# Spreading the first attention's queries by head dimension: one 2 MB load a block, and late inputs loaded ahead of it

## The chip, the core and the metric

The kernel runs on one core of a Trainium2 chip. The metric is the device time of one execution in microseconds. A core has TensorE (PE, with its weight loads PEld), VectorE (DVE), ScalarE (ACT), GpSimd (POOL) and SyncE (SP), which here only issues DMAs and waits. The core has 16 DMA engines.

## What is computed

The reference is two transformer layers on x of 4 x 512 x 128. Each layer is an attention and a mixture of experts with one expert a token, both with modulated layer norms and gated residuals. The change touches the first attention alone, which has 16 heads of 8 dimensions and a learned table of relative positions on the key side and on the value side:

```python
Q = (x @ Wq.T + bq).reshape(B, L, H, dk).transpose(0, 2, 1, 3)
K = (x @ Wk.T + bk).reshape(B, L, H, dk).transpose(0, 2, 1, 3)
rel_k = relative_k[rel_pos]                       # (L, L, dk)
scores = jnp.einsum('bhld,bhrd->bhlr', Q, K) * scale
scores = scores + jnp.einsum('bhld,lrd->bhlr', Q, rel_k)
attn = jax.nn.softmax(scores, axis=-1)
out = jnp.einsum('bhlr,bhrd->bhld', attn, V)
out = out + jnp.einsum('bhlr,lrd->bhld', attn, rel_v)
```

## The kernel before

**Setup.** x, the weights `wT` and the key table `rel_f` are loaded first on SP's queue (L356 to L358); constants come on ScalarE's queue. VectorE and ScalarE normalize x, TensorE turns it (L1196), and ScalarE writes it modulated to `h_all` (L1032). Then `product` makes four products for the queries of the first 128 positions (L1229) and sixteen for all keys (L1232). Each product's rows are cut into a high and a low half in 16 bits: ScalarE writes the high half (L1052 for q, L1049 for k), VectorE the rest (`low_half`, L635 for q, L631 for k). A quad of heads, 32 rows of the weights, stands four times in the 128 partitions: the queries have their high half in partitions 0 to 31 and their low half in 64 to 95. Before the change a row inside such 32 is head-in-quad times 8 plus dimension.

**Blocks and steps.** Queries are worked on in four blocks (`lb`) of 128 positions. A block has 16 groups of 8 positions (`k`), a group 4 steps (one for each batch), so there are 256 steps, and TensorE goes through them in pairs. For each step it makes the relative scores (L1255, stationary `q2st`, moving `rel_k`), the content scores on top (L1262, stationary `qst`, moving `k4`); VectorE takes the maximum (L659), ScalarE the exponential (L1063); four steps later TensorE turns the probabilities (L1196), VectorE (L654) or ScalarE (L1070) keeps them, and TensorE sums the relative values (L1291) and the values (L1310). The order of all this is written out by hand. The queries of the next block are produced at steps 17, 30, 34 and 46 of a block (`PREP_AT`).

**The stationary operands.** GpSimd makes both for each group, one group ahead of TensorE. `qst` (L457) is q4 times the mask `m_h4`. `q2st` (L461) comes from `q2`, in which every query value stands in 8 copies (`QG`), one for each position of a group, so that one matmul over 128 partitions can use 8 shifted copies of the key table at once; the mask `m_query` picks the copy. For the first group of a block GpSimd waits for the DMA that filled `q2` (semaphore `s_q2`). TensorE waits for `st_ready`, which q2st's instruction counts up. `q2` and `q4` have two halves, used by blocks in turn.

**How the copies are made.** SP's `spread_queries(lb)` waits for the queries (`pr_done`), stores the two halves of q4 to `query_halves` in DRAM (L364, two DMAs of 128 KB), waits for both, and loads them into `q2` (L373, two DMAs of 1 MB). On the DRAM side a row of (half, dimension) has 4 heads x 16 x 128 values, 16 KB. Each load takes 64 partitions: the outermost loop of its pattern is the copy (8, with a step of zero), then the dimension (8), then 16 KB in a piece. A partition is 64 x half + 8 x copy + dimension. `q_rows` is written with the heads outermost on the DRAM side. In block 0 the load also waits for the first norms, since x lies in q2's space; from block 2 on it waits for the half of q2 to be free.

**Late inputs.** After `spread_queries(0)` SP issues seven loads that are needed later: three bias rows, the router's bias and weights, the relative value table `rel_v` (a row of 28 KB to each partition, 3.5 MB), and `pick_lane` (0.5 MB), L391 to L396. Then it serves the other blocks, with `move_relative` between them.

Of the kernel before, what the change touches and what calls it, by code (L numbers as in the profile page):

```python
# [29 lines left out]
F16 = mybir.dt.float16  # L30
ALU = mybir.AluOpType
# [3 lines left out]
P = 128  # L35
B, L, D = 4, 512, 128
NT = B * L // P
CT = L // P
H, DK = 16, 8
HQ, H4 = 4, 4  # L40
QG = 8
# [4 lines left out]
XW = NDELTA - (QG - 1)  # L46
YW = NDELTA - (P - 1)
# [25 lines left out]
NLB = L // LB  # L73
# [48 lines left out]
def adaln_kernel(nc: bass.Bass, t: dict, out: bass.AP):  # L122
    with ExitStack() as ctx:
        def sb(name, shape, dt=F32):
            return ctx.enter_context(nc.sbuf_tensor(name, shape, dt))
# [4 lines left out]
        def bc(ap, shape):  # L130
            return ap.broadcast_to(shape)
# [15 lines left out]
        cst_h = sb("cst_h", [P, 2 * P + H4 + QG], F16)  # L147
        ones, strict = cst_h[:, 0:P], cst_h[:, P:2 * P]
        m_h4, m_query = cst_h[:, 2 * P:2 * P + H4], cst_h[:, 2 * P + H4:2 * P + H4 + QG]
        vec = sb("vec", [P, P])  # L150
# [8 lines left out]
        rel_k = sb("rel_k", [P, 2, XW], F16)  # L159
        rel_v = sb("rel_v", [P, YW, DK])  # L160
        brow = sb("brow", [P, 3, P])
        rb_row = sb("rb_row", [P, E1])
        rw = sb("rw", [P, 2, EP])
# [13 lines left out]
        q2 = sb("q2", [P, 2, H4, B * HQ, LB], F16)  # L177
# [35 lines left out]
        pick_lane = yT[:, :, :].rearrange("p u l -> p (u l)").rearrange("p (l m) -> p l m", l=QG)  # L213
# [63 lines left out]
        q_rows = nc.dram_tensor("query_halves", [NLB, 2, DK, H4, B * HQ * LB], F16).ap()  # L277
# [76 lines left out]
        def _(sp):  # L354
# [3 lines left out]
            sp.dma_start(rel_f, t["rel_k"]).then_inc(s_relk, 16)  # L358
            def spread_queries(lb):

                u = lb % 2
                sp.wait_ge(pr_done, HQ if lb == 0 else NPREP + HQ * lb)
                for a in range(2):
                    sp.dma_start(q_rows[lb, a].rearrange("d h x -> h d x"),  # L364
                                 q4[64 * a:64 * a + 32, u].rearrange("p b q l -> p (b q l)")).then_inc(s_qput, 16)
                sp.wait_ge(s_qput, 32 * (lb + 1))
                if lb == 0:
                    sp.wait_ge(n_norm, B)
                if lb >= 2:
                    sp.wait_ge(st_ready, GLB * (lb - 1))  # L370
                w = H4 * B * HQ * LB
                for a in range(2):
                    sp.dma_start(q2[64 * a:64 * a + 64, u].rearrange("p h x l -> p (h x l)"),  # L373
                                 bass.AP(q_rows.tensor, (2 * lb + a) * DK * w, [[0, QG], [w, DK], [1, w]])).then_inc(s_q2, 16)
# [15 lines left out]
            for n, src in enumerate((t["bv0"], t["bv1"], t["bout"])):  # L390
                sp.dma_start(brow[:, n, :], src.partition_broadcast(P)).then_inc(s_brow, 16)  # L391
            sp.dma_start(rb_row[:, :], t["router_b"].partition_broadcast(P)).then_inc(s_rt, 16)
            sp.dma_start(rw[:, :, :], t["router_w"]).then_inc(s_rt, 16)
            sp.dma_start(rel_v[:, :, :].rearrange("p y d -> p (y d)"),
                         bass.AP(t["rel_v"].tensor, 0, [[DK, P], [1, YW * DK]])).then_inc(s_relv, 16)
            sp.dma_start(pick_lane, t["pick_lane"]).then_inc(s_pick, 16)  # L396
# [4 lines left out]
            sp.wait_ge(s_q2, 16 * 2 * NLB)  # L401
# [41 lines left out]
        def _(pool):  # L443
            x = B * HQ
            shape = [P, x, QG, H4]
            for k in range(NG):
# [7 lines left out]
                if k >= 2:  # L454
# [3 lines left out]
                                   bc(m_h4.unsqueeze(1).unsqueeze(1), shape), ALU.mult)  # L458
                if k % GLB == 0:
                    pool.wait_ge(s_q2, 16 * 2 * (lb + 1))  # L460
# [1082 lines left out]
def constants():  # L1543
# [6 lines left out]
    for lane in range(QG):  # L1550
# [10 lines left out]
    i8 = p // DK % QG  # L1561
    cst_h = np.concatenate([np.ones((P, P)), p[None, :] > p[:, None], (p[:, None] // DK % H4) == np.arange(H4)[None, :],
                            i8[:, None] == QG - 1 - np.arange(QG)[None, :]], 1).astype(np.float16)
# [52 lines left out]
```

## Time and profile before

| | us |
|---|---|
| median of 3 runs | 915.02 (914.73 to 916.17) |
| profiled execution | 911.83 |
| its span | 910.0 |
| PE busy | 718.4 |
| PEld busy | 509.8 |
| DVE busy | 543.0 |
| ACT busy | 401.3 |
| POOL busy | 281.4 |

In forty slices of 22.75 us each (a digit is a tenth of the slice; PEclk is the clock granted to TensorE):

```profile
PE   4739999899998999989999974394069697436992
PEclk9969999999999999999999995597589989657997
DMA  3480002210013100030200041384100003007853
```

The first attention fills the slices up to about 530 us; the experts of the first layer, the second attention and its experts follow. A line number is that of the kernel before. "Idle before" in a row is the time in which that engine had nothing to do just before those instructions, and the arrow names what ended it.

### The profile page before, as it was taken

What the parts mean: (1) busy time and instruction counts of PE and PEld (TensorE: products, weight loads), DVE (VectorE), ACT (ScalarE), POOL (GpSimd) and SP (SyncE); (2) the same over time, 40 slices, a digit from 0 to 9 for tenths busy, and PEclk for the clock granted to TensorE, in tenths of its full rate; (3) what the DMA queues carried; (4) which work ended last, traced back from release to release, by engine and by line L of the source; (5) the groups of instructions that cost most, each with busy time, mean ns of one, the idle gap of its engine ahead of it and who ended that gap; (6) DMA issues with size and microseconds to landing.
All of it is one profiled execution on the core that took longest, in us unless ns stands there. A gap on an engine that the chain in (4) does not pass through costs nothing.

```text
span 910.0 us, 22197 instructions
## 1 busy us (share of the span) xinstructions
PE 718.4 (79%) x8869; PEld 509.8 (56%) x8869; DVE 543.0 (60%) x1273; ACT 401.3 (44%) x951; POOL 281.4 (31%) x260
## 2 busy tenths in 40 slices
PE   4739999899998999989999974394069697436992
PEld 2326666576665766656766644284046365326992
DVE  5607666566765667655667667531576756872554
ACT  3706666555665556645566532142032323203441
POOL 0014333333332333333333200372505242005751
PEclk9969999999999999999999995597589989657997
DMA  3480002210013100030200041384100003007853
GB/s 125 99 188 13 2 1 55 53 26 2 3 36 72 24 3 2 25 83 14 77 2 3 2 145 47 77 197 71 41 0 2 1 0 116 24 24 253 248 157 107
DMA packets 34142, 54.98 MB, mean 60 GB/s; under 512 B 8144, under 2 KB 26576, under 8 KB 33152
## 3 DMA queue, kind: packets, MB, share of 16 engines
q1 hardware_dynamic: 26384, 45.04, 17.7%
q0 software_dynamic: 2912, 5.97, 3.3%
q10 hardware_dynamic: 4752, 2.64, 1.0%
q8 instruction: 69, 1.13, 0.5%
q14 instruction: 25, 0.20, 0.1%
HBM read 44.98 MB, written 8.65 MB: 59 GB/s over the span
## 4 chain that ended last, share of the span: by engine, by line
PE 58%; DMA 15%; DVE 14%; POOL 5%; issue 4%; ACT 2%; SPq 1%; DVEq 0%; ACTq 0%; POOLq 0%
PE banks L1196 13%; PE banks L1255 10%; DMA q<-query_halves 10%; PE banks L1262 6%; PE banks L1310 4%; PE banks L1291 4%; POOL rel_v L479 3%; PE banks L1417 3%; PE banks L1414 2%; PE banks L1427 2%; PE banks L1486 2%; PE banks L1516 2%; PE banks L1229 2%; PE banks L1507 2%; DMA query_halves<-q 2%
## 5 line engine op out<-in xcount | busy, mean ns | idle before, releaser
L659 DVE TENSOR_REDUCE neg_max<-banks 128x1 f32<-128x512 f32 x256 | 175.5, 686 | 178.4 <-PE banks L1262 178.2
L1063 ACT ACTIVATE probs<-banks,neg_max 128x512 f32<-128x512 f32 x256 | 176.1, 688 | 185.3 <-DVE neg_max L659 185.3
L1255 PE MATMUL banks<-rel_k,q2st 128*128 128x512 f16 x512 | 135.2, 387 | 29.5 <-POOL q2st L461 29.5
L457 POOL TENSOR_TENSOR qst<-q,cst_h 128x512 f16<-128x512 f16 x64 | 66.6, 1041 | 277.2 <-PE banks L1262 272.0
L1196 PE MATMUL banks<-cst,probs 128*128 128x128 f32 x1024 | 139.1, 276 | 6.4 <-DVE ring L654 3.3
L1196 PEld LDWEIGHTS banks<-cst,probs 128*128 128x128 f32 x1024 | 120.9, 142 | 36.8 <-issue 10.7
L461 POOL TENSOR_TENSOR q2st<-q,cst_h 128x512 f16<-128x512 f16 x64 | 87.8, 1371 | 53.3 <-DMA q<-query_halves 53.3
L479 POOL DMA_INDIRECT rel_v<-tokens,tok_of x52 | 49.8, 958 | 136.4 <-DVE tok_of L860 62.4
L1255 PEld LDWEIGHTS banks<-rel_k,q2st 128*128 128x128 f16 x512 | 40.0, 98 | 88.6 <-issue 48.3
L654 DVE COPY ring<-banks 128x512 f32<-128x512 f32 x128 | 87.1, 681 | 1.9 <-PE banks L1196 1.8
L1070 ACT COPY ring<-banks 128x512 f32<-128x512 f32 x128 | 74.2, 580 | 22.2 <-PE banks L1196 22.2
L1262 PE MATMUL banks<-k,qst 128*32 128x512 f16 x1024 | 79.6, 386 | 1.4 <-issue 1.4
L1291 PE MATMUL banks<-ring,rel_v 128*16 128x128 f32 x2048 | 78.5, 273 | 0.3 <-DVE ring L654 0.3
L1196 PE MATMUL banks<-cst,x_norm 128*128 128x128 f32 x96 | 23.2, 401 | 62.4 <-DVE x_norm L557 38.5
L1291 PEld LDWEIGHTS banks<-ring,rel_v 128*16 128x16 f32 x2048 | 54.7, 97 | 29.0 <-issue 1.4
L1310 PE MATMUL banks<-ring,v_all 128*32 128x128 f32 x2048 | 67.0, 273 | 0.0
L1310 PEld LDWEIGHTS banks<-ring,v_all 128*32 128x32 f32 x2048 | 56.7, 110 | 0.5 <-issue 0.3
L1196 PEld LDWEIGHTS banks<-cst,x_norm 128*128 128x128 f32 x96 | 16.7, 211 | 67.3 <-DVE x_norm L557 40.8
L1063 ACT ACTIVATION_READ_ACCUMULATOR probs<-banks,neg_max 128x1 f32 x256 | 49.6, 194 | 0.0
L1417 PE MATMUL banks<-k,ring 128*128 128x128 f32 x300 | 45.9, 291 | 0.1
L896 DVE SCALAR_TENSOR_TENSOR q<-banks,ring,q 128x128 f32<-128x128 f32 x92 | 25.9, 345 | 31.1 <-ACT q L1120 31.1
L1120 ACT ACTIVATE q<-banks,ring 128x128 f32<-128x128 f32 x92 | 26.3, 368 | 34.1 <-PE banks L1417 34.1
(200 smaller groups left out, 981.8 us busy)
## 6 DMA issues: line engine op xcount, KB each, us to landing
ring<-in_experts_dram SPq DMA_DIRECT2D x23, 516.0 KB, 4.9
q<-query_halves SPq DMA_DIRECT2D x8, 1024.0 KB
ring<-in_experts_dram SPq DMA_DIRECT2D x29, 129.0 KB, 3.7
rel_v<-in_rel_v_dram SPq DMA_DIRECT2D x1, 3584.0 KB, 33.3
tokens<-x_norm SPq DMA_DIRECT2D x8, 256.0 KB, 2.3
rel_v<-in_w_dram SPq DMA_DIRECT2D x1, 2048.0 KB, 7.7
results_by_expert<-k ACTq DMA_DIRECT2D x29, 64.0 KB, 3.4
ring<-in_w_dram SPq DMA_DIRECT2D x1, 1792.0 KB, 7.2
```

The lines of the kernel that those rows point to most:

```text
L461: pool.tensor_tensor(q2st[:, u], q2[:, lb % 2, :, :, lanes].rearrange("p h x l -> p x l h"), bc(m_query.unsqueeze(1).unsqueeze(3), shape), ...
L479: pool.indirect_dma_start(out=x_row[n][:, j, :], out_offset=None, in_=x_rows, in_offset=bass.IndirectOffsetOnAxis(ap=tok_of[:, j:j + 1], a ...
L654: dve.tensor_copy(p_t[:, slot_of(group_at(s)), :, b, :], W[2 + k % 2].rearrange("p (c m) -> p c m", c=CT)).then_inc(kept_dve, 1)
L659: dve.tensor_reduce(neg_max[:, n % 4:n % 4 + 1], scores_bank(n), AX.X, ALU.max, negate=True).then_inc(max_ready, 1)
L1063: act.activation(probs[:, n % 4, :], scores_bank(n), ACT.Exp, bias=neg_max[:, n % 4:n % 4 + 1], accum_out=row_sum[:, b, g:g + 1]).then_inc ...
L1070: act.copy(p_t[:, slot_of(group_at(s)), :, b, :], W[2 + k % 2].rearrange("p (c m) -> p c m", c=CT)).then_inc(kept_act, 1)
L1196: ins = pe.transpose(dst[:, P * c:P * c + P], src(c), ident[:, :])
L1255: pe.matmul(scores_bank(n), q2st[:, u, HQ * b:HQ * b + HQ].rearrange("p q l h -> p (q l h)"), rel_k[:, half, XW - L - QG * g:XW - QG * g], ...
L1262: ins = pe.matmul(scores_bank(n)[32 * q:32 * q + 32, :], qst[:, s % 2, HQ * b + q].rearrange("p l h -> p (l h)"), k4[:, b, q, :], start=Fa ...
L1291: ins = pe.matmul(W[7][32 * pair:32 * pair + 2 * DK, P * (g % UG):P * (g % UG) + P], rel_v[:, y:y + 2, :].rearrange("p y d -> p (y d)"), c ...
L1310: ins = pe.matmul(W[4][32 * q:32 * q + 32, P * b:P * b + P], v_all[:, CT * b + c, 32 * q:32 * q + 32], p_t[:, lo:lo + UG, c, b, 32 * q:32 ...
L1417: ins = pe.matmul(W[2 * (j % 2)][:, P * f:P * f + P], w1[:, u, P * f:P * f + P], xT[:, j % 2, :], start=True, stop=True)
```

## The change

It has three parts. (1) The rows of the query and key products are permuted, by the host's arrangement of the weights, biases and key table: inside 32 rows a row is now dimension times 4 plus head-in-quad. The mask for qst becomes `m_quad`, for the new order; `m_query` follows it. (2) The stores keep that order on the DRAM side, and the two loads of 1 MB become one load of 2 MB into 128 partitions, whose outermost loop is the row (16, for half and dimension), then the copy (8), then 16 KB in a piece. (3) The seven late loads go ahead of `spread_queries(0)`.

```diff
-        cst_h = sb("cst_h", [P, 2 * P + H4 + QG], F16)
+        cst_h = sb("cst_h", [P, 2 * P + 2 * H4 + QG], F16)
+        m_quad = cst_h[:, 2 * P + H4 + QG:2 * P + 2 * H4 + QG]
...
             sp.dma_start(rel_f, t["rel_k"]).then_inc(s_relk, 16)
+            for n, src in enumerate((t["bv0"], t["bv1"], t["bout"])):
+                sp.dma_start(brow[:, n, :], src.partition_broadcast(P)).then_inc(s_brow, 16)
+            sp.dma_start(rb_row[:, :], t["router_b"].partition_broadcast(P)).then_inc(s_rt, 16)
+            sp.dma_start(rw[:, :, :], t["router_w"]).then_inc(s_rt, 16)
+            sp.dma_start(rel_v[:, :, :].rearrange("p y d -> p (y d)"),
+                         bass.AP(t["rel_v"].tensor, 0, [[DK, P], [1, YW * DK]])).then_inc(s_relv, 16)
+            sp.dma_start(pick_lane, t["pick_lane"]).then_inc(s_pick, 16)
             def spread_queries(lb):
...
                 for a in range(2):
-                    sp.dma_start(q_rows[lb, a].rearrange("d h x -> h d x"),
+                    sp.dma_start(q_rows[lb, a].rearrange("d h x -> (d h) x"),
                                  q4[64 * a:64 * a + 32, u].rearrange("p b q l -> p (b q l)")).then_inc(s_qput, 16)
...
                 w = H4 * B * HQ * LB
-                for a in range(2):
-                    sp.dma_start(q2[64 * a:64 * a + 64, u].rearrange("p h x l -> p (h x l)"),
-                                 bass.AP(q_rows.tensor, (2 * lb + a) * DK * w, [[0, QG], [w, DK], [1, w]])).then_inc(s_q2, 16)
+                sp.dma_start(q2[:, u].rearrange("p h x l -> p (h x l)"),
+                             bass.AP(q_rows.tensor, 2 * lb * DK * w, [[w, 2 * DK], [0, QG], [1, w]])).then_inc(s_q2, 16)
...
             spread_queries(0)
-            for n, src in enumerate((t["bv0"], t["bv1"], t["bout"])):
-                sp.dma_start(brow[:, n, :], src.partition_broadcast(P)).then_inc(s_brow, 16)
-            sp.dma_start(rb_row[:, :], t["router_b"].partition_broadcast(P)).then_inc(s_rt, 16)
-            sp.dma_start(rw[:, :, :], t["router_w"]).then_inc(s_rt, 16)
-            sp.dma_start(rel_v[:, :, :].rearrange("p y d -> p (y d)"),
-                         bass.AP(t["rel_v"].tensor, 0, [[DK, P], [1, YW * DK]])).then_inc(s_relv, 16)
-            sp.dma_start(pick_lane, t["pick_lane"]).then_inc(s_pick, 16)
...
-                                   bc(m_h4.unsqueeze(1).unsqueeze(1), shape), ALU.mult)
+                                   bc(m_quad.unsqueeze(1).unsqueeze(1), shape), ALU.mult)
                 if k % GLB == 0:
-                    pool.wait_ge(s_q2, 16 * 2 * (lb + 1))
+                    pool.wait_ge(s_q2, 16 * (lb + 1))
...
-    i8 = p // DK % QG
+    i8 = p % QG
...
+    by_dim = [a["L0_attn_" + n].reshape(HQ, H4, DK, D).transpose(0, 2, 1, 3).reshape(P, D) for n in ("Wq", "Wk")]
...
-    rel_k = _np.tile(_np.concatenate([table[:, i:i + XW] for i in range(QG)], 0), (2, 1))
+    rel_k = _np.tile(_np.stack([table[:, i:i + XW] for i in range(QG)], 1).reshape(QG * DK, XW), (2, 1))
```

## Rows read from the trace of the kernel before

**Rows 1.** The page's chain that ended last: shares of the span by line.

```profile
PE banks L1196 13%; PE banks L1255 10%; DMA q<-query_halves 10%; PE banks L1262 6%; PE banks L1310 4%; PE banks L1291 4%; POOL rel_v L479 3%; PE banks L1417 3%; PE banks L1414 2%; PE banks L1427 2%; PE banks L1486 2%; PE banks L1516 2%; PE banks L1229 2%; PE banks L1507 2%; DMA query_halves<-q 2%
```

**Rows 2.** Waits of the whole span: who for whom, us in total, times, longest.

```profile
POOL q2st L461 <- DMA q<-query_halves: 53.3, 4, 30.0
...
PE banks L1255 <- POOL q2st L461: 29.5, 4, 20.4
```

**Rows 3.** The chain in order of time, blocks 0 and 1: start us, us, what.

```profile
29.18 3.93 DMA query_halves<-q
...
33.78 25.56 DMA q<-query_halves
...
59.41 1.37 POOL q2st L461
...
60.92 1.86 PE banks L1255 x4
...
150.37 20.91 DMA q<-query_halves
```

**Rows 4.** Timeline, keys' products and their low halves: start us, us, engine, line, operation.

```profile
26.60 13.90 PE L1232 MATMUL banks<-h_all,ring 128*128 128x512 f32 x32
...
28.47 13.63 DVE L631 SCALAR_TENSOR_TENSOR k<-banks,bks,k 128x512 f16<-128x512 f32 x16 [0.19 <-ACT k L1049]
```

**Rows 5.** Timeline of TensorE over the edge from block 0 to block 1.

```profile
167.96 0.61 PE L1262 MATMUL banks<-k,qst 128*32 128x512 f16 x8
...
172.76 1.83 PE L1255 MATMUL banks<-rel_k,q2st 128*128 128x512 f16 x4 [3.75 <-POOL q2st L461]
...
176.23 0.62 PE L1262 MATMUL banks<-k,qst 128*32 128x512 f16 x8
...
179.05 0.61 PE L1262 MATMUL banks<-k,qst 128*32 128x512 f16 x8
```

**Rows 6.** Windows: stretch, length, busy by engine (x instructions), PEclk, DMA share, GB/s.

```profile
155.00:165.00 10.00, 10.00 (x180) 7.16 (x176) 6.71 (x12) 5.93 (x15) 3.38 (x3) 1.00 0.49 107
...
767.00:772.00 5.00, 3.03 (x28) 2.84 (x26) 4.41 (x14) 1.52 (x2) 0.00 (x0) 1.00 0.92 379
...
42.00:43.20 1.20, 0.00 (x0) 0.00 (x0) 0.10 (x1) 0.61 (x1) 0.00 (x0) 0.98 1.51 300
```

**Rows 7.** The page's DMA issues: count, KB each, median us from issue to landing.

```profile
rel_v<-in_rel_v_dram SPq DMA_DIRECT2D x1, 3584.0 KB, 33.3
tokens<-x_norm SPq DMA_DIRECT2D x8, 256.0 KB, 2.3
rel_v<-in_w_dram SPq DMA_DIRECT2D x1, 2048.0 KB, 7.7
```

**Rows 8.** Timeline of TensorE, content scores before and over the edges of blocks 2, 3.

```profile
261.67 0.61 PE L1262 MATMUL banks<-k,qst 128*32 128x512 f16 x8
...
288.85 0.61 PE L1262 MATMUL banks<-k,qst 128*32 128x512 f16 x8
...
295.52 0.62 PE L1262 MATMUL banks<-k,qst 128*32 128x512 f16 x8
...
378.14 0.61 PE L1262 MATMUL banks<-k,qst 128*32 128x512 f16 x8
...
401.63 0.61 PE L1262 MATMUL banks<-k,qst 128*32 128x512 f16 x8
...
413.99 0.61 PE L1262 MATMUL banks<-k,qst 128*32 128x512 f16 x8
```

**Rows 9.** Waits of TensorE from 270 to 289 us.

```profile
PE banks L1196 <- issue: 1.7, 1, 1.7
PE banks L1262 <- issue: 1.4, 1, 1.4
```

**Rows 10.** DMA queues, 268 to 284 us: packets, MB, share of 16 engines.

```profile
q8 instruction: 2, 0.03, 1.1%
```

**Rows 11.** Timeline of SP's queue, one of the seven late loads.

```profile
36.81 0.43 SPq L394 DMA_DIRECT2D rel_v<-in_rel_v_dram x1
```

More of the change, by code:

```diff
@@ L400, in _ @@
             sp.wait_ge(st_ready, GLB * (NLB - 1))
-            sp.wait_ge(s_q2, 16 * 2 * NLB)
+            sp.wait_ge(s_q2, 16 * NLB)
             sp.dma_start(x_tok, t["x"].rearrange("b (c p) d -> p (b c) d", p=P)).then_inc(s_xagain, 16)
@@ L1560, in constants @@
     cst = np.concatenate([np.asarray(parts[k], np.float32) for k in CST], 1)
-    i8 = p // DK % QG
+    i8 = p % QG
     cst_h = np.concatenate([np.ones((P, P)), p[None, :] > p[:, None], (p[:, None] // DK % H4) == np.arange(H4)[None, :],
-                            i8[:, None] == QG - 1 - np.arange(QG)[None, :]], 1).astype(np.float16)
+                            i8[:, None] == QG - 1 - np.arange(QG)[None, :],
+                            (p[:, None] % H4) == np.arange(H4)[None, :]], 1).astype(np.float16)
     return cst, cst_h, pick_lane
@@ L1579 @@
     for at_row, name in ((R_BQ, "bq"), (R_BK, "bk")):
-        rows[at_row:at_row + HQ] = _np.tile(a["L0_attn_" + name].reshape(HQ, 1, 32), (1, 4, 1)).reshape(HQ, P)
-    weights = [a["L0_attn_" + n] for n in ("Wq", "Wk", "Wv", "Wo")] + [a["L1_attn_Wqkv"][P * j:P * j + P] for j in range(3)] + [a["L1_attn_Wout"]]
+        bias = a["L0_attn_" + name].reshape(HQ, H4, DK).transpose(0, 2, 1)
+        rows[at_row:at_row + HQ] = _np.tile(bias.reshape(HQ, 1, 32), (1, 4, 1)).reshape(HQ, P)
+    by_dim = [a["L0_attn_" + n].reshape(HQ, H4, DK, D).transpose(0, 2, 1, 3).reshape(P, D) for n in ("Wq", "Wk")]
+    weights = by_dim + [a["L0_attn_" + n] for n in ("Wv", "Wo")] + [a["L1_attn_Wqkv"][P * j:P * j + P] for j in range(3)] + [a["L1_attn_Wout"]]
     delta = _np.arange(-(L - 1), L) + MAXLEN - 1
```

## The prediction

> **What bounds the kernel now.** I began with the chain that ended last, by line: ahead of everything but two lines of TensorE stands one transfer, the load of q2 from query_halves, at 10% of the span [rows 1]. The waits say who pays. GpSimd stands 53.3 us in four waits before a q2st that needs this load, and TensorE stands 29.5 us in four waits before its relative scores (L1255), which need that q2st [rows 2]. So only a part of the transfer counts, and each of the four blocks has to be read by itself.
>
> Block 0 is fully exposed. The store to query_halves takes 3.93 us, the load 25.56, the q2st 1.37, and TensorE's first L1255 begins at 60.92 [rows 3]. TensorE had ended the keys' products at 40.50, and VectorE ends the keys' low halves at 28.47 + 13.63 = 42.10, which TensorE waits for as well [rows 4]. In blocks 1 to 3 the queries of the next block are stored nine pairs of steps before they are needed (the load of block 1 is under way from 150.37 to 171.28 [rows 3]), and only the tail sticks out. Between such places attention runs at TensorE's own pace: a pair of steps takes 179.05 - 176.23 = 2.82 us from one L1262 to the next [rows 5].
>
> **Why the load is slow.** In ten microseconds of this load the 16 DMA engines are busy for a share of 0.49, at 107 GB/s [rows 6]. I read this as eight engines that never rest and eight that do nothing, each of the eight at 107 / 8 = 13.4 GB/s. The load of the second experts' weights has the same size, 2048 KB, and also a row of 16 KB to each partition. Near it the share is 0.92 at 379 GB/s [rows 6], or 379 / (16 x 0.92) = 26 GB/s for a busy engine, and it lands 7.7 us after its issue [rows 7]. So there are two faults: half of the engines, and half of the pace of each. Before, all eight copies walk through the same 16 KB row together, because the copy is the outermost loop of the access pattern. After, the row is outermost (16 rows) and each row's eight copies follow one another.
>
> The Trainium skill's page "DMA: Bandwidth & Descriptors", section "Why a DMA increments its semaphore by 16 and not by 1", has a DMA run on the largest number of engines, at most 16, that divides the slowest dimension of both sides. By it the loads go from 8 engines to 16, and the stores from 4 (the outer h of the DRAM side) to 16; the share of 0.49 agrees for the load. Its section "Specifications" has about 27 GiB/s for an engine, by which the old load would take about 9 us for its data; the trace has 20.9, so here the measurement decides. If the stores stayed at four engines, the load would land at 40.8 and the first L1255 begin at 42.3, which takes 0.2 us from the sum. By the page's rate the new load would need about 5 us for its data and be hidden too, so the sum would be the same.
>
> **Block 0, part by part.** The stores: two of 128 KB; the nearest row with rows of whole partitions on 16 engines is the 256 KB store of tokens, 2.3 us to landing [rows 7]. Bounds: 2.3 us, and 3.93 as now. I take 2.3, so the stored queries are in DRAM at 29.18 + 2.3 = 31.5. The load: the nearest row is the 7.7 us of the experts' weights, so it lands at 31.5 + 7.7 = 39.2. If an engine keeps its 13.4 GB/s, 2.1 MB on sixteen take 9.8 us, and with 2.2 us before the first byte (7.7 less the 5.5 us of 2.1 MB at 379 GB/s) it lands at 43.5. I take 39.2, as both the number of engines and the common address are what the edit changes. Then q2st ends at 40.6, 1.5 us before VectorE's 42.10, and the first L1255 starts at about 42.15: **18.8 us** earlier. It would wait for VectorE next, not for the load.
>
> The clock: TensorE is idle from 40.50 to 42.15. In the trace it was still granted 0.98 from 42.00 to 43.20 with no matmul since 40.50 [rows 4, 6], so an idle time of 1.65 us keeps the upper level (2.4 GHz). Before, after 20 us of idleness, four L1255 took 1.86 us where 0.97 to 1.04 is usual [rows 3, 5], and the products behind them were slow as well. I count **1.3 us** for it; block 1 below shows 1.7 for the same kind of restart.
>
> **Blocks 1 to 3.** Here I compare L1262 with L1262 over the place. Block 1: 167.96 to 179.05 is 11.09 us for two pairs, which need 5.64: 5.45 too long, of which 3.75 is the idle time before L1255 and the other 1.7 work at half speed [rows 5]. Block 3: 401.63 to 413.99 is 12.36: 6.72 too long. Block 2: 288.85 to 295.52 is 6.67: only 1.03, but there TensorE had been held up earlier. From 261.67 to 288.85 it took 27.18 us for what block 3 does in 401.63 - 378.14 = 23.49, so 3.69 more [rows 8]. Two idle times of 1.7 and 1.4 us there have no releaser but "issue", and the queue that brings instructions fetched twice in this stretch [rows 9, 10]: I read them as fetches that stood behind 16 KB packets. Sum: 5.45 + 1.03 + 3.69 + 6.72 = **16.9 us**. The new load of block 1 would start some 2 us earlier than 150.37, as the stores are shorter, and land at 148.4 + 7.7 = 156, or at 160 at the slow pace of an engine, and L1255 wants it at about 167.5. So the waits go whichever pace holds. What is late next in these places is TensorE itself, at 2.82 us a pair. Fetches can still fall into a load: three loads of 5.5 us on sixteen engines, in place of three of some 20 us on eight. I give back **1.0 us**, between 0 and the 3.7 of now.
>
> **The late inputs.** Seven DMAs move ahead of block 0's stores on SP's queue; 3.5 MB of rel_v is nearly all of it [rows 7]. An issue costs SP 0.43 us [rows 11], so seven end near 7 us, where SP had been idle until 28.31. All that the setup needs (x, the weights, the key table) is issued ahead of them on the same queue. With the other six it is about 4.4 MB, 11.6 us at 379 GB/s; behind the key table, whose turn comes by about 10, they are gone by about 22, ahead of the stores at 28.31. What hides them is the norms and products, where hardly any transfer runs; without this cover they would cost block 0's load the 25.56 - 20.91 = 4.7 us that they cost now [rows 3]. The danger is a fetch of instructions or a table of ScalarE held up between 10 and 22 us: 0 to 2 us. I take 0, as no row shows one, and leave the 2 us to rival 4.
>
> **No cost**: the new mask has the form of the old, so each qst of GpSimd keeps its shape; the permuted columns change no shape on TensorE; one issue less a block saves SP 0.6 us that nobody waits for, now that the load has slack.
>
> **Sum.** 18.8 + 1.3 + 16.9 - 1.0 = 36.0 us. The profiled execution took 911.83 us (span 910.0), so 875.8; the median of the runs is 3.2 above it, and I carry that over: 915.0 - 36.0 = **879.0 us**. All that follows attention moves with its end.
>
> **Rivals.**
> 1. Sixteen engines, each still at 13.4 GB/s, because many readers of one small tensor are slow whatever their order. For it: nothing in the trace shows this tensor read faster. Block 0's load lands at 43.5, q2st ends at 44.9, L1255 loses 2.8 us and the clock's 1.3: 883.1. Blocks 1 to 3 keep their gain. Chance 0.15.
> 2. The edit does not widen the load: eight engines at 13.4, 20.9 us. Block 0 then starts at 31.5 + 20.9 + 1.4 = 53.8, 7.1 less, and blocks 1 to 3 gain the stores' 1.6 us each, 4.8: 903. Against it: only an outermost eight explains 0.49. Chance 0.05. The page's rule above speaks against it too.
> 3. Slower than before: 16 rows lie 16 KB apart, and if all sixteen engines meet in one part of the memory, the tensor gives less than now. The point from which this decides is block 0's wait: 60.92 - 1.4 - 31.5 = 28 us for 2.1 MB, 75 GB/s, against 107 now. At half of now (53 GB/s, 40 us) block 0 costs 12 us more and each later block 40 - 20.9 - 1.6 = 17.5: 65 us, 980. Against it: the weights' load with the same rows reached 379 GB/s. Chance 0.03.
> 4. The moved inputs or the fetches disturb more than I count: setup held up by 2 us and the 3.7 us of fetches still there: 883.7. Chance 0.12.
>
> The forecast has the remaining 0.65, by itself 875 to 882. The range reaches over rivals 1 and 4 and, below, to a further 4 us from blocks whose restarts are cheaper than counted: 873 to 886. A measurement of this kernel can tell about 0.2% from no change, 1.8 us; only rival 3, or a mishap of that size, ends near or above it: faster 0.96, same 0.01, slower 0.03.
>
> **What would show it.** Right: L461's wait for q<-query_halves in block 0 near 10 us and none in the others; the first L1255 at 42.2 with TensorE's idle time before it ended by VectorE; the load at 5 to 6 us of DMA share near 0.9; L1262 to L1262 at 2.82 over the blocks' edges; granted clock 1.00 from 42 to 530. Wrong: L461 still released by the DMA after 41 us (rival 1, 2 or 3, told apart by the share and GB/s of the load), or an idle time on TensorE or ScalarE between 10 and 28 us that was not there (rival 4).

## The result and the profile after

| | before | after |
|---|---|---|
| median, us | 915.22 (914.73 to 916.17) | 888.48 (886.43 to 891.41) |
| ratio, 95% interval | | 0.9709 (0.9678 to 0.9740) |
| profiled execution, its span | 911.83, 910.0 | 891.41, 889.6 |
| POOL's waits for q<-query_halves | 53.3 in four | 14.1 in one |
| PE's waits for q2st | 29.5 in four | 4.5 in one |

The change takes 26.7 us from the median, where the prediction had 36.0; it forecast 879.0 us, and 888.5 were measured, 9.5 more. The page of the kernel after, PE, PEclk and DMA in forty slices of 22.24 us:

```profile
PE   4899999999989999999999852782279696527992
...
PEclk9989999999999999999999965796579899657996
DMA  8500004000040000403000220691000003108853
...
PE banks L1196 16%; PE banks L1255 13%; PE banks L1262 7%; PE banks L1310 6%; PE banks L1291 6%; POOL rel_v L479 3%; PE banks L1417 3%; PE banks L1414 2%; PE banks L1427 2%; PE banks L1486 2%; PE banks L1516 2%; PE banks L1229 2%; PE banks L1507 2%; DMA rel_v<-tokens,tok_of 2%; POOL x_norm L502 2%
...
q<-query_halves SPq DMA_DIRECT2D x4, 2048.0 KB, 13.0
...
rel_v<-in_rel_v_dram SPq DMA_DIRECT2D x1, 3584.0 KB, 16.3
```

The transfer that held 10% of the chain [rows 1] is no longer among its lines. But it lands 13.0 us after its issue, where 7.7 was taken. The waits of the whole span tell what is left of [rows 2], and two of TensorE's have "issue" for a releaser:

```profile
POOL q2st L461 <- DMA q<-query_halves: 14.1, 1, 14.1
...
PE banks L1255 <- POOL q2st L461: 4.5, 1, 4.5
...
PE banks L1196 <- issue: 2.9, 1, 2.9
...
PE banks L1310 <- issue: 1.6, 1, 1.6
```

**Block 0.** The chain of waits in order of time answers to [rows 3]:

```profile
28.86 2.03 DMA query_halves<-q
...
30.91 12.65 DMA q<-query_halves
...
43.62 1.36 POOL q2st L461
...
45.12 1.86 PE banks L1255 x4
```

The stores are as fast as forecast, the load isn't. The first L1255 starts at 45.12, where 42.15 was expected, after q2st, not after VectorE. Windows of the kernel after, columns as in [rows 6]; the first two lie in the loads of blocks 0 and 1:

```profile
34.00:42.00 8.00, 6.66 (x16) 2.66 (x14) 7.04 (x10) 7.34 (x10) 0.00 (x0) 1.00 0.96 199
135.00:143.00 8.00, 8.00 (x159) 5.81 (x156) 4.65 (x8) 5.00 (x13) 2.79 (x3) 1.00 0.94 199
...
46.00:48.00 2.00, 2.00 (x9) 1.64 (x8) 0.00 (x0) 0.00 (x0) 1.30 (x1) 0.50 0.03 8
```

A share of 0.96 says that all sixteen engines are busy. 199 / (16 x 0.96) = 13.0 GB/s says that each goes at the pace of the old load. Half of the fault is cured, the number of engines; the pace isn't. And TensorE, after 4.46 us of idleness, is granted 0.50 from 46 to 48 us, the lower of its two levels (1.2 GHz), so its first L1255 takes 1.86 us as before.

**Blocks 1 to 3.** All waits for q2st are gone, and over the edges two L1262 are 2.82 us apart. But in block 2's load, long before the edge, TensorE stands. Its timeline:

```profile
251.03 0.61 PE L1262 MATMUL banks<-k,qst 128*32 128x512 f16 x8
...
253.76 0.60 PE L1196 MATMUL banks<-cst,probs 128*128 128x128 f32 x4
257.29 0.65 PE L1196 MATMUL banks<-cst,probs 128*128 128x128 f32 x4 [2.93 <-issue]
257.88 0.66 PE L1262 MATMUL banks<-k,qst 128*32 128x512 f16 x8
...
263.20 0.61 PE L1262 MATMUL banks<-k,qst 128*32 128x512 f16 x8
```

From one L1262 to the next it is 6.85 and 5.32 us, where a pair with L1310 in it needs 3.70: 4.77 us lost, more than the 3.69 before. In block 3 the interval at 371.26 is 5.70: another 2.0, where before there was nothing:

```profile
371.26 0.62 PE L1262 MATMUL banks<-k,qst 128*32 128x512 f16 x8
...
374.56 0.63 PE L1310 MATMUL banks<-ring,v_all 128*32 128x128 f32 x11 [1.60 <-issue]
...
376.96 0.62 PE L1262 MATMUL banks<-k,qst 128*32 128x512 f16 x8
```

The load of block 2 is issued at 244.18 and lands 13.3 us later, that of block 3 at 360.97 and 13.3 us later: the first stall lies in a load of queries, the second in the last 1.5 us of one. The instruction queue moved nothing from 240 to 254 us; its next packet comes in the tail of the load. DMA queues, 254 to 257 us:

```profile
q8 instruction: 1, 0.02, 2.8%
```

The DMA records of the trace give the times. This packet, 16 KB, starts at 254.52 and ends at 255.88, and TensorE goes on 1.4 us later; the packet before it had started 16.4 us earlier. At the second stall one runs from 372.00 to 373.28, 14.0 us behind the one before it, and TensorE goes on 1.3 us after its end. In all 13 "issue" waits over 1 us in attention, in the traces of the two kernels and of the timed experiments, such a packet ends 1.3 to 1.7 us before TensorE goes on: the stalls are late fetches of instructions.

**Where the 25.1 us of attention come from.** The first L1262 goes from 64.07 to 48.62, 15.45 us. From first to last L1262 it was 451.80 us and is 442.17, 9.63 less. What follows attention took 394.1 us in the profiled execution before and 398.8 in that after; in the profiles of the experiments below it took 393.9 to 396.2. It differs between executions by some 5 us, and the change does not touch it. So the profiled executions show 20.4 us of gain (25.1 less 4.7), while the medians show 26.7.

### The profile page after: what moved, and what is told of

Read it like the earlier page. It is cut to its first block, busy times and chain, and to the rows that moved or that the text cites. A ratio compares the mean times of both kernels' runs of the same rounds, so it can differ in the third digit from the quotient of the medians.

```text
span 889.6 us, 22193 instructions
## 1 busy us (share of the span) xinstructions
PE 721.4 (81%) x8869; PEld 512.5 (58%) x8869; DVE 542.9 (61%) x1273; ACT 401.3 (45%) x951; POOL 280.6 (32%) x260
## 3 DMA queue, kind: packets, MB, share of 16 engines
q8 instruction: 69, 1.13, 0.6%
## 4 chain that ended last, share of the span: by engine, by line
PE 69%; DVE 14%; DMA 6%; POOL 5%; issue 4%; ACT 2%; SPq 0%; DVEq 0%; ACTq 0%; POOLq 0%
PE banks L1196 16%; PE banks L1255 13%; PE banks L1262 7%; PE banks L1310 6%; PE banks L1291 6%; POOL rel_v L479 3%; PE banks L1417 3%; PE banks L1414 2%; PE banks L1427 2%; PE banks L1486 2%; PE banks L1516 2%; PE banks L1229 2%; PE banks L1507 2%; DMA rel_v<-tokens,tok_of 2%; POOL x_norm L502 2%
## 5 line engine op out<-in xcount | busy, mean ns | idle before, releaser
L1255 PE MATMUL banks<-rel_k,q2st 128*128 128x512 f16 x512 | 134.1, 385 | 4.5 <-POOL q2st L461 4.5
L461 POOL TENSOR_TENSOR q2st<-q,cst_h 128x512 f16<-128x512 f16 x64 | 87.8, 1371 | 14.1 <-DMA q<-query_halves 14.1
L1262 PE MATMUL banks<-k,qst 128*32 128x512 f16 x1024 | 79.2, 386 | 0.0
L1255 PEld LDWEIGHTS banks<-rel_k,q2st 128*128 128x128 f16 x512 | 39.9, 98 | 63.8 <-issue 33.1
L1310 PE MATMUL banks<-ring,v_all 128*32 128x128 f32 x2048 | 67.9, 275 | 1.6 <-issue 1.6
L1310 PEld LDWEIGHTS banks<-ring,v_all 128*32 128x32 f32 x2048 | 57.4, 111 | 2.2 <-issue 1.9
## 6 DMA issues: line engine op xcount, KB each, us to landing
rel_v<-in_rel_v_dram SPq DMA_DIRECT2D x1, 3584.0 KB, 16.3
```

The source lines that it names most:

```text
L461: pool.tensor_tensor(q2st[:, u], q2[:, lb % 2, :, :, lanes].rearrange("p h x l -> p x l h"), bc(m_query.unsqueeze(1).unsqueeze(3), shape), ...
L1255: pe.matmul(scores_bank(n), q2st[:, u, HQ * b:HQ * b + HQ].rearrange("p q l h -> p (q l h)"), rel_k[:, half, XW - L - QG * g:XW - QG * g], ...
L1262: ins = pe.matmul(scores_bank(n)[32 * q:32 * q + 32, :], qst[:, s % 2, HQ * b + q].rearrange("p l h -> p (l h)"), k4[:, b, q, :], start=Fa ...
L1310: ins = pe.matmul(W[4][32 * q:32 * q + 32, P * b:P * b + P], v_all[:, CT * b + c, 32 * q:32 * q + 32], p_t[:, lo:lo + UG, c, b, 32 * q:32 ...
```

## The experiments

Each edit is against the kernel after, but for the first timed one. "Probes" are kernels that run extra loads of 2 MB from w2_1, the second experts' weights in DRAM, into a half of q2 that is free at the time; they tell the price of one access pattern each, and their own time is of no interest. Three theories stood for the slow engines: many readers of one row (*repeats*), this tensor, or the rows' place.

**1. Which property makes the load slow?**

```diff
+sp.dma_start(q2_words[:, 4096:8192], t["w2_1"])                                          # 128 rows
+... bass.AP(t["w2_1"].tensor, 0, [[4096, 16], [0, 8], [1, 4096]])                        # 16 rows x 8
+... bass.AP(t["w2_1"].tensor, 0, [[0, 8], [4096, 16], [1, 4096]])                        # 8 x 16 rows
+... bass.AP(t["w2_1"].tensor, 0, [[8 * 4096, 16], [0, 8], [1, 4096]])
+... bass.AP(q_rows.tensor, 0, [[8192, 16], [0, 8], [1, 8192]])                           # queries again
+... bass.AP(t["w2_1"].tensor, 0, [[8, 128], [1, 4096]])                                  # shifted by 32 B
+... bass.AP(t["w2_1"].tensor, 0, [[4096, 64], [0, 2], [1, 4096]])                        # 64 rows x 2
+4 x bass.AP(t["w2_1"].tensor, 1024 * c, [[4096, 16], [0, 8], [1, 1024]])
```

> The changed kernel with eight more loads of 2 MB put into the free half of q2 while SP has nothing to do (four after block 0's load, four after block 1's queries are moved), each waited for before the next. Their data is used by nobody. 1: 128 different rows of 16 KB of the second experts' weights. 2: 16 such rows, each read 8 times running (the new load's pattern). 3: the same, copies outermost (the old pattern). 4: as 2 with rows 128 KB apart. 5: block 0's queries again. 6: 128 rows shifted by 32 bytes each. 7: 64 rows, each twice. 8: as 2, in four DMAs of 4 KB a row. Theory 'repeats' (an engine is slow where it reads a row it has just read): 1 and 6 land after 7 to 8 us, 2, 4, 5 and 8 after 12 to 13, 3 after 20, 7 in between or 12. Theory 'tensor' (query_halves is read slowly from anywhere): 1, 2, 4, 6, 7 land after 7 to 8 us, 3 after 12, and 5 alone after 12 to 13. Theory 'spacing' (sixteen engines in step, 16 KB apart): 1 and 4 after 7 to 8, 2 and 5 after 12 to 13.

Waits of SP's queue; each row names the line of the load that SP issues next, so it is the tail of the load before it: L401 ends 128 rows, L403 16 rows x 8, L405 8 x 16 rows, L417 the shifted rows, L420 64 rows x 2.

```profile
SPq L405 <- DMA q<-in_w_dram: 21.4, 1, 21.4
...
SPq L403 <- DMA q<-in_w_dram: 11.5, 1, 11.5
SPq L401 <- DMA q<-in_w_dram: 8.4, 1, 8.4
SPq L417 <- DMA q<-in_w_dram: 7.9, 1, 7.9
SPq L420 <- DMA q<-in_w_dram: 7.3, 1, 7.3
```

From issue to landing: 8.8 us for 128 rows, 12.1 for 16 x 8, 22.1 for 8 x 16, 12.8 with the rows 128 KB apart, 13.2 for the queries again, 8.3 for rows that overlap but for 32 bytes, 7.9 for 64 rows x 2, 11.9 for 16 x 8 in four DMAs of 4 KB pieces. The weights with this pattern are as slow as the queries: it is not the tensor, and not the rows' place. 128 readers of nearly one row are fast: it is not a crowd at one address either. That leaves the pattern 16 x 8 itself.

**2. The late inputs alone** (before, with only part 3 of the change):

```diff
 sp.dma_start(rel_f, t["rel_k"]).then_inc(s_relk, 16)
+(the seven late loads)
...
 spread_queries(0)
-(the seven late loads)
```

> The kernel before with the seven late loads ahead of block 0's stores and nothing else. Theory 'own price': block 0's load then has the DMA engines to itself and takes 20.9 us in place of 25.6, L1255 begins 4.7 us earlier, about 910.5 us in all, as the edges of the other blocks stay. Rival: part of the 25.6 is block 0's own (TensorE and the setup), and the gain is under 2 us.

908.92 us (907.61 to 912.11), ratio 0.9950 (0.9920 to 0.9981). Block 0's load takes 21.18 us in place of 25.56 and L1255 starts at 56.52, 4.40 earlier: of the prediction's 4.7 us that is nearly all, in the old kernel.

**3. The spread alone** (after, with the seven loads back behind `spread_queries(0)`, the same lines moved the other way):

> The changed kernel with the seven late loads back behind block 0's. Theory: the load's packets take turns with 3.5 MB of rel_v on all sixteen engines, and as both are on one queue, issued in order, the load loses 1 to 5 us; 1 to 5 us slower than the changed kernel. Rival: as sixteen engines take the load first, the late ones only queue behind it, and the time is that of the changed kernel within 1 us.

888.32 us (882.63 to 891.06), 0.9717 (0.9693 to 0.9741), as the kernel after. The load takes 12.40 us in the chain, 12.65 in the kernel after. The expectation of 1 to 5 us more missed and its rival held: the late loads behind it cost it nothing that shows, and in the new kernel part 3 is worth nothing measurable.

**4. The load in four DMAs by head, 4 KB pieces:**

```diff
-                sp.dma_start(q2[:, u].rearrange("p h x l -> p (h x l)"),
-                             bass.AP(q_rows.tensor, 2 * lb * DK * w, [[w, 2 * DK], [0, QG], [1, w]])).then_inc(s_q2, 16)
+                part = w // H4
+                for h in range(H4):
+                    sp.dma_start(q2[:, u, h].rearrange("p x l -> p (x l)"),
+                                 bass.AP(q_rows.tensor, 2 * lb * DK * w + h * part, [[w, 2 * DK], [0, QG], [1, part]])).then_inc(s_q2, 16)
```

> The changed kernel with each block's load cut in four DMAs, one for each head of a quad: 4 KB in a piece in place of 16. Theory 'fetch behind the load' (TensorE's instruction fetch waits until an engine is through all that one DMA gave it, 8 pieces of 16 KB, 10 us): with a quarter of that the fetches take their turn, TensorE's idle times released by issue (2.9 and 1.6 us) go, and the kernel gains 5 to 7 us: 881 to 883. Rival 'fetches wait anyway' (the idle times come with any load that keeps all engines busy): 888 within 2 us. If a repeated row is the cause of the slow pace, the load itself still takes 12 to 13 us.

883.06 us (876.86 to 884.38), 0.9648 (0.9627 to 0.9670). In TensorE's waits from 48 to 480 us one "issue" of 1.0 us is left:

```profile
PE banks L1198 <- issue: 1.0, 1, 1.0
```

The interval at block 2 is 4.93 and then 3.70, and that at block 3 is 3.78. The load gets faster too: 11.1 us from its first issue to landing, at 244 GB/s from 32 to 40 us. So this run alone doesn't part the size of the pieces from the load's length.

**5. Repeats against shape:**

```diff
+[[4096, 16], [65536, 8], [1, 4096]]     # 16 x 8, all 128 rows distinct
+[[4096, 16], [8, 8], [1, 4096]]         # 16 x 8, shifted by 32 B
+[[4096, 32], [0, 4], [1, 4096]]         # 32 rows x 4
+4 x 32 partitions [[4096, 16], [0, 2], [1, 4096]]; 2 x 64 partitions [[4096, 16], [0, 4], [1, 4096]]
...
```

> Eight more loads of 2 MB in the changed kernel, as in the first such run, their data used by nobody. 1: the new pattern's form, 16 x 8 rows of 16 KB, but all 128 different. 2: 16 rows, the 8 copies each shifted by 32 bytes. 3: 32 rows, each 4 times. 4: four DMAs of 32 partitions, each with 16 rows twice. 5: two DMAs of 64 partitions, 16 rows four times. 6: four DMAs of 128 different rows, 4 KB each. 7: as 4, each DMA with other rows. 8: as 4, two sets of rows in turn. Theory 'same address' (it is the same bytes asked for by several reads in flight that go slowly): 1, 2, 6 and 7 land after 8 to 9 us, 3, 4 and 5 after 12 to 13, 8 between. Rival 'form' (the pattern's zero step or its three dimensions cost the engine): 1 or 2 take 12 to 13 too. Rival 'number of copies in one DMA': 4 takes 8 to 9 where 3 and 5 take 12.

Windows, in the load of 16 x 8 distinct rows and in that of 32 rows x 4:

```profile
46.00:54.00 8.00, 8.00 (x61) 5.42 (x60) 4.37 (x7) 3.06 (x9) 2.64 (x3) 0.86 0.93 194
70.00:74.00 4.00, 4.00 (x43) 2.38 (x42) 2.20 (x4) 2.03 (x5) 1.11 (x1) 1.00 0.94 393
```

With no row read twice the engines go at 194 / (16 x 0.93) = 13.0 GB/s (landing after 12.6 us); with each row read four times at 393 / (16 x 0.94) = 26.1 (8.9 us). The shifted rows land after 11.9 us, the four DMAs of 32 partitions after 13.2 (12.3 with other rows in each), the two of 64 after 12.6, and 128 different rows in 4 KB pieces after 8.9. The theory of repeats has fallen; what seemed to count now was how many turns the outermost loop has, 16 or 32.

**6. Do the loads make the stalls of "issue"?** Blocks 2 and 3 get no load and use the queries of blocks 0 and 1.

```diff
-                sp.dma_start(q2[:, u] ...
+                if lb < 2:
+                    sp.dma_start(q2[:, u] ...
```

> The changed kernel without the loads into q2 for blocks 2 and 3, which then use the queries of blocks 0 and 1 for their relative scores: that part of the result is another. Theory 'fetch behind the load': TensorE's idle times released by issue between 240 and 380 us (2.9 and 1.6 us, with what follows them 6.8) go, so about 7 us less than the changed kernel, 881. Rival 'fetches are late by themselves': within 1 us of the changed kernel.

> The changed kernel as it is, for the comparison with the others of this group on the same chip: 886 to 891, idle times of TensorE released by issue in or at the end of the loads of blocks 2 and 3.

878.49 us (877.75 to 881.27) against 887.54 (882.70 to 891.56) of the kernel after beside it, 9.0 less. No wait of TensorE for "issue" is left from 48 to 480 us, and at both places the L1262 are 3.70 us apart. The stalls come from the loads. They cost 6.8 us by their intervals. The two profiled executions also differ by 9.0 us, of which 7.0 lie between first and last L1262 (442.12 and 435.12); the first L1262 is 1.6 earlier (47.90 and 46.26), where nothing was changed.

**7. The load in four DMAs of 32 partitions, 16 rows x 2** (with mask and table to suit):

```diff
+                for j in range(4):
+                    sp.dma_start(q2[32 * j:32 * j + 32, u].rearrange("p h x l -> p (h x l)"),
+                                 bass.AP(q_rows.tensor, 2 * lb * DK * w, [[w, 2 * DK], [0, 2], [1, w]])).then_inc(s_q2, 16)
```

> The changed kernel with a block's load in four DMAs of 32 partitions, each 16 rows of 16 KB twice, and the key table and the mask arranged to suit. An engine gets two pieces of 16 KB from a DMA, as many bytes as in the kernel with four loads by head. Theory 'fetch behind the load' in bytes given to an engine: the idle times go, and as with four loads 881 to 884. If a row read twice is fast whatever came before, the load takes some 8 us, block 0 starts at 42.2 and it is 880; if the repetition counts across DMAs, the load keeps 11 to 13 us. Rival 'size of a piece': with pieces of 16 KB the idle times stay, 886 to 889.

887.56 us (884.98 to 891.34), 0.9722 (0.9692 to 0.9752): no gain. The theory that counted the bytes of one DMA had 881 to 884; the rival, the size of a piece, had 886 to 889. Each DMA gives an engine two pieces of 16 KB in place of eight, and two "issue" waits remain (columns as above):

```profile
PE banks L1197 <- issue: 1.9, 1, 1.9
PE banks L1311 <- issue: 1.1, 1, 1.1
```

**8. Fewer partitions.** By then I held that an engine is slow where its share of one DMA is one turn of the outermost loop.

```diff
+4 x 32 partitions [[4096, 32], [1, 4096]]          # distinct rows
+8 x 16 partitions [[4096, 16], [1, 4096]]
+2 x 64 partitions [[4096, 32], [0, 2], [1, 4096]]; 2 x 64 partitions [[4096, 64], [1, 4096]]
+4 x 128 partitions, 4 KB pieces [[4096, 32], [0, 4], [1, 1024]]
```

> Six more groups of loads of 2 MB in all in the changed kernel, their data used by nobody. 1: four DMAs of 32 different rows of 16 KB to 32 partitions. 2: eight DMAs of 16 different rows to 16 partitions. 3: two DMAs of 32 rows twice (64 partitions). 4: two DMAs of 64 different rows. 5: four DMAs of 4 KB pieces, 32 rows four times. 6: 16 x 8 rows, all different, again. Theory 'outermost loop of 16' (an engine that gets one turn of the outermost loop is slow, one that gets two or more is fast): a 16 KB piece takes about 0.61 us in 1, 3 and 4, and 1.27 in 2 and 6; in 5 a 4 KB piece takes 0.16 in place of 0.27. Rival 'several descriptors for one engine in a DMA of few rows': 1 and 3 are slow as well, 4 fast. Rival 'a third dimension together with 16': 2 is fast, 6 slow.

Windows, in this order (16 x 8 different rows, once more, landed after 12.0 us):

```profile
46.00:53.00 7.00, 7.00 (x51) 4.21 (x51) 3.94 (x7) 2.37 (x7) 1.80 (x2) 0.83 0.90 187
58.00:71.00 13.00, 13.00 (x156) 8.34 (x154) 8.69 (x14) 9.79 (x25) 6.62 (x6) 1.00 1.03 121
79.00:86.00 7.00, 6.66 (x116) 4.30 (x115) 4.62 (x7) 4.34 (x11) 2.36 (x2) 0.99 0.92 192
183.00:190.00 7.00, 7.00 (x81) 4.45 (x80) 3.77 (x6) 3.61 (x10) 2.37 (x2) 1.00 0.97 201
195.00:200.00 5.00, 5.00 (x115) 3.72 (x106) 2.75 (x5) 2.94 (x8) 1.31 (x2) 1.00 0.92 322
```

13.0 GB/s an engine on 32 partitions, 7.3 on 16, 13.0 and 13.0 on 64, whether the outermost loop has 32 turns or 64, and 21.9 on 128 with pieces of 4 KB. My theory fell: 64 turns are slow on 64 partitions. Half the pace on 32 and on 64 partitions, a quarter on 16, full only on 128, and there only with 32 turns or more: that looks like something that engines share on the side of the partitions.

**9. The queries stored twice**, so that one load with an outermost loop of 32 can make the copies (with mask and table to suit); then the same with four DMAs by head:

```diff
-                for a in range(2):
-                    sp.dma_start(q_rows[lb, a]...
+                for c in range(2):
+                    for a in range(2):
+                        sp.dma_start(q_rows[lb, c, a]...
...
-                             bass.AP(q_rows.tensor, 2 * lb * DK * w, [[w, 2 * DK], [0, QG], [1, w]])).then_inc(s_q2, 16)
+                             bass.AP(q_rows.tensor, 4 * lb * DK * w, [[w, 4 * DK], [0, 4], [1, w]])).then_inc(s_q2, 16)
...
-    i8 = p % QG
+    i8 = p // 64 * 4 + p % 4
```

> The changed kernel with the queries stored twice (four stores of 128 KB a block) and one load whose outermost loop is 32 (2 times 16 rows), then 4 copies; key table and mask to suit. Theory 'outermost loop of 16 is slow': the load lands 9 us after its issue in place of 13, the stores cost 1.3 us more, so block 0's L1255 begins 2.5 us earlier, and the DMA engines are free for the instruction fetch after 5 us in place of 10, so the idle times of blocks 2 and 3 shrink from 6.8 us to under 2: 879 to 882. Rival (the pace is the tensor's): the load stays at 13 us, L1255 is 1.3 us later and the time 888 to 890.

> As the kernel that stores the queries twice, with the load in four DMAs by head, 4 KB in a piece, outermost loop 32. Both cures together: a piece takes 0.16 us in place of 0.27, the load lands about 8 us after its first issue, L1255 begins at about 42.2, bounded by VectorE, and no idle time released by issue is left in blocks 2 and 3: 876 to 880. If the two cures are one and the same, it is that of the four loads by head, 883, within 2 us.

879.12 us (876.68 to 880.57), 0.9618 (0.9594 to 0.9643), and 876.41 (875.05 to 878.03), **0.9593 (0.9569 to 0.9617)**. The second's median is 2.7 us lower, but the intervals overlap and attention ends no earlier in its profile (last L1262 at 480.74, in the first at 479.18), so no part of it is shown to be faster. The load of the first lands after 8.4 us; the four of the second take 10.1 us in block 0 from the first issue to the last landing, TensorE waits for q2st there, and the first L1262 comes at 45.82, against 44.25 in the first. The expectation of about 8 us missed. In the window of the first one's load, and in its chain, is what the prediction had expected of the change itself:

```profile
34.00:39.00 5.00, 5.00 (x13) 2.23 (x12) 4.37 (x6) 4.58 (x6) 0.00 (x0) 1.00 0.86 367
```

```profile
41.59 0.76 DVE k L632
...
42.40 1.04 PE banks L1256 x4
```

26.7 GB/s an engine, and the first relative scores wait for VectorE's low halves, at full clock. The first L1262 comes 19.8 us earlier than before the change, and first to last L1262 take 434.93 us, 16.9 less: 36.7 us in attention, where the prediction had 36.0. In neither kernel does TensorE wait for "issue" between 48 and 480 us; a load with whole 16 KB pieces is harmless there once it is over in half the time.

**10. Is it the partitions' ports?** Each DMA writes 16 KB to each of 8 partitions, on eight engines (share 0.49 in the first window below); only the choice of partitions differs.

```diff
+q2_words[0:29:4]       and three more, each shifted by one    # every 4th partition of 0 to 31
+q2_words[0:57:8]       ...                                    # every 8th of 0 to 63
+q2_words[0:8:1]        ...                                    # neighbours
+q2_words[0:113:16]     ...                                    # every 16th of 0 to 127
+q2_words[64:93:4]      ...                                    # every 4th of 64 to 95
```

> Five groups of four DMAs of 8 rows of 16 KB each in the changed kernel (512 KB a group, read from the second experts' weights, used by nobody); each DMA runs on 8 engines, one row to an engine. They differ only in the partitions that the 8 rows go to. 1: every fourth partition of 0 to 31. 2: every eighth of 0 to 59. 3: eight neighbours. 4: every sixteenth of 0 to 115. 5: every fourth of 64 to 95. The Trainium skill's page 'SBUF — State Buffer', section 'Door 1: The DMA port swizzle', names a port by bits 2 to 4 and bit 6 of the partition number. Theory 'ports' (engines that write behind one port at the same time share its pace; four neighbours, and the partitions 32 further on, share one): the 8 rows meet 8 ports in 1 and 5, so a piece takes 0.61 us; 4 ports in 2 and 4, 1.2 to 1.3 us; 2 ports in 3, 2.2 to 2.5 us. Rival 'source or engines' (the pace hangs on how many engines or rows a DMA has): the same in all five. Rival 'neighbours only' (what counts is that partitions are 8 or fewer apart): 3 slow, 4 as fast as 1.

By the DMA records of the trace a piece of 16 KB most often takes 0.62 us in the first and the last (medians of 32 pieces 0.68 and 0.65), 1.28 with every 8th and every 16th (medians 1.13 and 1.19), 2.0 with neighbours (median 2.01). Windows of the second, third, fourth and fifth:

```profile
52.00:54.50 2.50, 2.50 (x25) 1.72 (x24) 1.71 (x4) 1.36 (x5) 1.24 (x1) 1.00 0.49 98
59.00:64.00 5.00, 5.00 (x68) 3.10 (x69) 3.69 (x6) 3.90 (x10) 2.09 (x3) 1.00 0.43 56
...
178.30:180.50 2.20, 2.20 (x33) 1.27 (x33) 1.44 (x3) 0.71 (x3) 1.18 (x2) 1.00 0.34 67
184.00:186.80 2.80, 2.80 (x38) 1.77 (x37) 1.58 (x4) 2.38 (x7) 0.97 (x1) 1.00 0.28 111
```

By GB/s over 16 x share: 12.5, 8.1, 12.3 and 24.8 GB/s an engine. The same bytes, engines and piece size; only the partitions' numbers move the pace by three. Eight engines that write to eight groups of four partitions go at 24.8 GB/s, eight on the two groups of the neighbours at 8.1. Every 8th of 0 to 63 is slow although its eight partitions all lie in different fours. Every 4th of 64 to 95 has partitions 4, 8 and 16 apart too, and is fast; what the two cases of half the pace have and the fast ones haven't are partitions 32 or more apart, and pairs just 32 apart, four in each case, would give the half.

The Trainium skill's page "SBUF — State Buffer", section "Door 1: The DMA port swizzle (why [64,N] ≈ [32,N])", states this sharing: 16 ports, the port given by bits 2 to 4 and bit 6 of the partition's number, so that 0 to 31 reach eight ports and 0 to 63 no more. By that rule the five cases have 8, 4, 2, 4 and 8 ports for eight engines; the traces agree (0.62, 1.28, 2.0, 1.28, 0.62 us), but for the neighbours, where four on a port would give 4 x 0.62 = 2.5, an estimate; the DMAs of 16 partitions in experiment 8, four engines on a port by the same rule, had 2.2.

**What follows for the change's load.** Its outermost loop has 16 turns of 8 partitions. If engine n takes turn n, it fills partitions 8n to 8n + 7; with all in step, sixteen engines stand on eight ports at a time, two on each: half the pace, as measured. That each engine takes one turn is inferred; the traces have no partition for a piece. By the same reading the old load's eight engines stood on four ports, with 13.4 GB/s each. The Trainium skill's page "DMA: Bandwidth & Descriptors", section "The descriptor swizzle", has a transfer to 128 partitions dealt out so that each engine writes to one port of its own, four neighbours and the four that lie 32 further. The fast loads of this case, with 32, 64 or 128 turns, agree with it (26 to 27 GB/s). An engine that takes a whole turn of 8 neighbours can't be on one such port for all of it.

## Why the prediction missed, point by point

- **What bounds the kernel:** right. The waits for the load in all four blocks were the price, and they went where the load got out of the way.
- **"So there are two faults":** right as a diagnosis, and half right as a forecast. The number of engines doubled (share 0.49 to 0.96). **The step that failed is the load's term, "I take 39.2, as both the number of engines and the common address are what the edit changes"**: there is no common address in this (experiments 1 and 5). The 7.7 us of the experts' weights came from a row of the same bytes with another outermost loop. 12.65 us were measured, and 43.56 for the landing, where the working at an engine's old pace gave 43.5. Rival 1 so had this landing right to 0.1 us, in part by luck: it gave the load 12.0 us from 31.5, and 12.65 from 30.91 were measured. Its reason was false ("many readers of one small tensor"), its chance small (0.15), and its time, 883.1, 5.4 too low, as it too had 1.0 for the fetches. With a load of 26.7 GB/s an engine (experiment 9) attention gains the 36 us forecast: what failed in the sum hangs on this one term.
- **Stores:** 2.3 us taken, 2.03 measured.
- **Block 0:** 20.1 us with the clock, measured 15.45 at the first L1262, 4.65 less: 2.97 from L1255's later start, the rest from matmuls at the lower level.
- **Clock:** the prediction counted on an idle time of 1.65 us, at the end of which the upper level holds; 4.46 us came, with 0.80 granted from 40.7 to 45 and 0.50 from 45 to 49. The stored-twice kernel has an idle time of 1.66 and an L1255 x4 of 1.04, as forecast.
- **Blocks 1 to 3, waits for the load:** right. 5.45, 1.03 and 6.72 us are recovered in full, since even a load of 13 us lands before L1255 wants it.
- **"I give back 1.0 us" for fetches: mis-sized, and the larger part of the miss.** They take 6.8, above the 3.7 that bounded the term. The prediction had seen the mechanism [rows 9, 10] and thought a load of 5.5 us on sixteen engines gentler than one of 20 on eight. The load took 13, on all sixteen, so that a fetch found no idle engine; that this is why it waited is argued, that the load makes it wait is shown (experiment 6). From first to last L1262 it is 9.63 in place of 15.9 us: 5.8 by this and 0.5 by a second pair at the lower clock (3.96 us in place of 3.48).
- **Late inputs:** they hide under norms and products as forecast (rel_v lands 16.3 us after its issue, and the keys' products end at 40.66, 0.16 later than before). Their price of 4.7 was right for the old kernel (experiment 2) and is nothing in the new (experiment 3), so the 18.8 us of block 0 were not a sum of separate gains.
- **Sum:** 10.9 us short in attention (36.0 less 25.1). By medians the miss is 9.5; the difference of 1.4 is within what the part behind attention varies by.
- **Rivals 2 and 3:** neither came; the load has sixteen engines and is faster than before. Of rival 4 the half with the fetches came, at almost twice its price, the other half not.

## What to carry to other kernels

Check a load's shape by the pace of a busy engine (GB/s over 16 x share), not by share or width alone: here 13 GB/s at a share near 1 meant that the engines shared something. Take the duration of a load only from one with the same loops on both sides, outermost loop included; in this kernel 32 turns in place of 16, bought with two more small stores a block, were worth some 8 to 9 us. A long load of large pieces also held up TensorE's own instructions here: shorten such a load or cut it by columns, and count the stalls in a stretch that seems to wait for nothing.

## What was not expected of the hardware

- Engines on partitions 32 apart halve each other's pace (1.28 in place of 0.62 us for 16 KB); that it is this distance rests on the rule of ports beside these figures. Eight neighbours written by eight engines take 2.0.
- Cutting a load into four DMAs of 4 KB pieces cures most of the stalls (1.0 us in place of 4.5) at the same outer loops. Cutting it by partitions, pieces of 16 KB kept, leaves 3.0.
- TensorE's clock after an idle time is not set by its length alone. Before the first relative scores TensorE was idle for 2.90 us in experiment 4, and four matmuls took 1.02; in the four-DMA kernel of experiment 9 it was idle for 2.88 and they took 1.86. From 42.6 to 44.4 us the granted clock was 1.00 in the one and 0.50 in the other, where it had fallen in the idle time already (0.88 from 39.8 to 42.6). Timelines of experiment 4's kernel and of experiment 9's:

```profile
42.67 1.02 PE L1257 MATMUL banks<-rel_k,q2st 128*128 128x512 f16 x4 [2.90 <-POOL q2st L463]
```

```profile
42.71 1.86 PE L1258 MATMUL banks<-rel_k,q2st 128*128 128x512 f16 x4 [2.88 <-POOL q2st L464]
```

In experiment 3 the idle time was 4.20 us, and the clock fell only after it, behind four matmuls that still took 1.02 (0.93 granted from 43.6 to 44.8, 0.50 from 44.8 to 47.2):

```profile
43.67 1.02 PE L1255 MATMUL banks<-rel_k,q2st 128*128 128x512 f16 x4 [4.20 <-POOL q2st L461]
44.53 1.80 PE L1236 MATMUL banks<-wT,h_all 128*128 128x128 f32 x8
```

So the price of an idle time can come behind its end. Why experiment 4 kept its pace and the four-DMA kernel of experiment 9 did not stays open; no run was made for it. Open too is why neighbours take 2.0 us, and whether the changed kernel's fetch waited for one engine's eight pieces or for the whole load; without loads both stalls are gone, and each ends just behind a fetch, which is all that is shown.
